# Stores of prepared values, queries and keys moved from SyncE's DMA queue to ScalarE's

**Trace summary.** The page is one execution under the profiler, slowest core; times in us unless marked ns, Lnnn a source line. Parts: engine busy times, 40 slices in busy tenths (PEclk is TensorE's granted clock), DMA queues, the critical chain, the costliest instruction groups (busy, mean ns, idle before and its releaser), DMA issues.

```text
span 1309.4 us, 23314 instructions
## 1 busy us (share of the span) xinstructions
PE 1289.6 (98%) x7532; PEld 816.1 (62%) x7532; DVE 760.5 (58%) x1459; ACT 746.1 (57%) x987; POOL 187.5 (14%) x336
## 2 busy tenths in 40 slices
PE   8998999999999999999999999999999999999996
PEld 6665333333333333333788888888888888888885
DVE  6997174737373744345863846728557375483733
ACT  5777999999999999999322212213232122221311
POOL 4676030303121211122000000000000000000000
PEclk9998999999999999999999999999999999999998
DMA  5679744444454444330120100201102001020000
GB/s 190 230 252 262 221 122 133 122 121 133 112 141 134 119 122 126 93 101 5 44 55 1 52 14 5 59 0 48 16 0 64 0 32 32 0 60 4 17 1 18
DMA packets 96405, 106.81 MB, mean 82 GB/s; under 512 B 43584, under 2 KB 57792, under 8 KB 94912
## 3 DMA queue, kind: packets, MB, share of 16 engines
q1 hardware_dynamic: 95744, 105.59, 28.7%
q10 hardware_dynamic: 576, 0.15, 0.0%
HBM read 68.45 MB, written 33.55 MB: 78 GB/s over the span
## 4 chain that ended last, share of the span: by engine, by line
PE 89%; DVE 5%; issue 2%; DMA 2%; SPq 1%; ACT 1%; DVEq 0%; ACTq 0%
PE psum L1629 49%; PE psum L1191 18%; PE psum L1168 13%; PE psum L667 4%; PE psum L1326 2%; PE psum L672 2%; DVE den L1245 2%; PE psum L648 1%; DMA qk_parts<-lo 1%; SPq L727 1%; DVE staged L1258 1%; DMA KT<-qk_parts 1%; PE psum L640 1%; DVE Wr L1256 0%; DMA X<-x 0%
## 5 line engine op out<-in xcount | busy, mean ns | idle before, releaser
L1150 ACT ACTIVATE probs<-psum 128x1024 f32<-128x1024 f32 x544 | 499.6, 1279 | 4.1 <-PE psum L1168 3.9
L1191 PE MATMUL psum<-probs,V 128*32 128x512 f32 (+3 forms) x2560 | 305.4, 541 | 0.0
L1168 PEld LDWEIGHTS psum<-QT,KT 64*128 64x128 f32 x1280 | 108.5, 185 | 237.9 <-ACT probs L1150 190.6
L1707 ACT ACTIVATE temp<-psum,S_scales 128x512 f32<-128x512 f32 x128 | 86.6, 688 | 269.9 <-PE psum L1629 250.9
L1629 PE MATMUL psum<-ha_s,Wr 128*128 128x512 f32 x1024 | 235.1, 391 | 0.0
L1168 PE MATMUL psum<-QT,KT 64*128 64x512 f32 (+3 forms) x1280 | 230.4, 434 | 4.5 <-ACTq L1143 2.1
L1629 PE MATMUL psum<-hb_s,Wr 128*128 128x512 f32 x1024 | 233.4, 389 | 0.0
L1629 PEld LDWEIGHTS psum<-ha_s,Wr 128*128 128x128 f32 x1024 | 192.2, 188 | 40.1
L1629 PEld LDWEIGHTS psum<-hb_s,Wr 128*128 128x128 f32 x1024 | 192.2, 188 | 39.9
L1120 POOL TENSOR_SCALAR_AFFINE_SELECT probs<-probs 128x256 f32<-128x256 f32 x256 | 105.7, 434 | 368.4 <-ACT probs L1150 360.6
L1727 DVE CAST ha_s<-temp 128x512 fp32r<-128x512 f32 x128 | 54.6, 427 | 145.6 <-ACT temp L1707 143.4
(11 more groups left out here) (103 smaller groups left out, 887.9 us busy)
## 6 DMA issues: line engine op xcount, KB each, us to landing
KT<-qk_parts SPq DMA_DIRECT2D x256, 64.0 KB, 2.9
QT<-qk_parts SPq DMA_DIRECT2D x256, 64.0 KB, 2.5
staged<-wffn SPq DMA_DIRECT2D x11, 1024.0 KB, 5.5
v_all<-vst SPq DMA_DIRECT2D x8, 1024.0 KB, 5.3
qk_parts<-hi SPq DMA_DIRECT2D x16, 512.0 KB, 5.0
qk_parts<-lo SPq DMA_DIRECT2D x16, 512.0 KB, 6.0
V<-v_all SPq DMA_DIRECT2D x32, 256.0 KB, 3.2
x_in<-x SPq DMA_DIRECT2D x9, 512.0 KB, 3.9
```

The lines of the kernel that those rows point to most:

```text
L1150: nc.scalar.activation(probs[turn_of(u, i, NPB)][:, 0:n], p_s[turn_of(u, i, NSB)][:, 0:n], ACT.Exp).then_inc(probs_ready, 1)
L1168: ins = pe.matmul(p_s[turn_of(u, i, NSB)][:, n * QW + c:n * QW + c + w], KT[rows, h // 2, kb * P:(kb + 1) * P], QT[rows, h // 2, qt * QW + ...
L1191: ins = pe.matmul(p_o[order % 2][h * STRIP:(h + 1) * STRIP, q0:q0 + w], V[:, kb, h, :], probs[turn_of(u, i, NPB)][:, n * QW + c:n * QW + c ...
L1707: nc.scalar.activation(dst, bank[n % NBK][:], ACT.Gelu, scale=S[:, layer, m:m + 1]).then_inc(h23_ready, 1)
```

**Starting point.**

| what | value |
|---|---|
| time, median of 3 runs | 1310.12 us (1309.19 to 1311.15) |
| the profiled execution's own time, its span | 1311.17 us, 1309.4 us |
| busy share of the span: PE, DVE, ACT, POOL | 98%, 58%, 57%, 14% |
| 60 to 100 us: PE, DVE, ACT busy, granted clock | 40.00, 37.62, 28.46 us, 1.00 |
| 100 to 125 us: PE, ACT busy, granted clock | 21.51, 17.46 us, 0.96 |
| 125 to 135 us: PE, ACT busy, granted clock | 9.85, 8.82 us, 0.58 |
| 145 to 300 us: ACT busy | all of it |
| four DMA issues of ScalarE at 1.16 to 3.03 us | 0.43, 0.45, 0.45, 0.45 us |
| five stores of one piece, issued behind loads from 105.24 to 110.31 us | 5.07 us |
| ACT rms waiting for DVE ms, 25 to 150 us | 23.6 us in 28 waits |

**Reference program.**

```python
h = layernorm(x)
q, k, v = h @ Wq, h @ Wk, h @ Wv                 # 16 heads of 16
q, k = rope(rmsnorm(q, q_norm_w)), rope(rmsnorm(k, k_norm_w))
a = softmax(q @ k.T / 4 + causal) @ v
x = x + layernorm(a @ Wo)
h = layernorm(x)
h = silu(h @ w1.T * s1) * (h @ w2.T * s2)
h = gelu(h @ h1.T * t1);  h = gelu(h @ h2.T * t2)
out = x + layernorm(h @ w3.T * s3)
```

**Change tried.** The stores of pieces 0 to 6 are issued by ScalarE, those of a piece at the end of the third tile of the next. SyncE issues the loads of the first unit, each after a wait for its piece's stores, and then the stores of piece 7. `store_v` and `store_parts` have the same bodies as before, with the engine as an argument.

```diff
+    def store_v(eng, it):
+        keys = slice(piece_of(it) * KPQ, (piece_of(it) + 1) * KPQ)
+        units = slice(batch_of(it) * H // QH, (batch_of(it) + 1) * H // QH)
+        eng.wait_ge(v_ready, at(it, TG, TG))
+        eng.dma_start(v_all[units].rearrange("u p k e -> p u k e")[:, :, keys],
+                     vst[it % 2][:]).then_inc(v_out[it % 2], 16)
+
+    def store_parts(eng, it):
+        for part, (buf, ready) in enumerate(((hi, hi_ready), (lo, lo_ready))):
+            eng.wait_ge(ready, at(it, TG, TG))
+            for qk in range(2):
+                dst = qk_parts[part, qk, batch_of(it)].rearrange("(c p) t -> p c t", p=P)[
+                    :, :, piece_of(it) * QW:(piece_of(it) + 1) * QW]
+                eng.dma_start(dst, buf[:, it % 2, 2 * qk:2 * qk + 2, :].bitcast(F32)).then_inc(parts_out[it % 2], 16)
...
-        for it in range(NPIECE):
-            store_v(it)
-            store_parts(it)
-            if it >= NQT - 1 and it < NPIECE - 1:
-                load(it - NQT + 1)
+        for it in range(NQT):
+            load(it)
+        store_v(sp, NPIECE - 1)
+        store_parts(sp, NPIECE - 1)
...
             if n >= 2:
                 put_hi(act, n - 2)
+            if n >= TG + 2 and j == 2:
+                store_v(act, it - 1)
+                store_parts(act, it - 1)
```

More of the change, by code:

```diff
@@ L407, in sync @@
             load_x(it)
[L409 to L422, removed]
         def load(it):
```

**Outcome.** Change in run time: +2.6%.

The changed kernel takes 1345.51 us (median of 4 runs, 1340.64 to 1347.48) where the kernel before, in runs beside it, takes 1310.48 us: 35 us more, a ratio of 1.0264 with a 95% interval of 1.025 to 1.0278. It is slower, as forecast, but by more than twice the forecast 16 us, though still inside the range of 1311 to 1348 us.

A forecast was written before the change was run, and what follows sets the result against it. TensorE was taken to set the pace in the preparation, hanging directly on ScalarE, and ScalarE to bound attention, so delays reach the end. 1310 + 21 (holds) - 5 (removed waits, low clock) = 1326 us, range 1311 to 1348 us.

The forecast's parts named there:

- the forecast 16 us: Whole kernel: 21 us added by holds less 5 us of gains, from 1310 to 1326 us.
- the sign: Whole kernel: the change makes it slower, chance 0.83, against 0.10 faster and 0.07 within 0.2%.
- a hold of ScalarE between hi and xnT is passed on whole: Preparation of values, queries and keys: always-busy TensorE hangs on ScalarE's xnT copy, so any hold there delays it fully.
- The hold of one piece, taken as 3.5 less 0.5, 3.0 us, 21 us in all: Preparation: five DMA issues hold ScalarE 3.5 us, the hi cast hides 0.5; seven pieces at 3.0 add 21 us.
- Lower clock in the new gaps: Preparation: new gaps of TensorE might lower its clock and cost more; no size given.
- Waits for stores that go, 3.1 us: Late preparation: ScalarE's waits of 1.6 and 1.5 us for stores behind loads in SyncE's queue go, saving 3.1 us.
- Perhaps 2 us from the low clock at the start of attention: Stretch at 125 to 135 us, granted clock 0.58, following the late-wait gaps: perhaps 2 us of it go.
- Earlier loads gain nothing: First round's loads, issued earlier: nothing more gained, as no wait for them shows.
- 5 us of gains: Late preparation and start of attention: 3.1 us of removed store waits and perhaps 2 us of low clock, subtracted as 5.

**Why the prediction was right about the sign and wrong about the size.**

**Main cause, shown.** In the changed kernel ScalarE issues the five stores of a piece in a row, 4.8 to 5.1 us each time, between the cast of `hi` (the high part of q and k) and the next `xn` and `xnT` (the scaled tile and its turned copy). They stand ahead of `xn` in ScalarE's program, so `xn` comes 4.2 us late (24.9 us in six waits), starting 0.11 us after the last issue. TensorE, which needs it and was busy all the time from 60 to 100 us before, stands still for it (22.6 us in these six holds) and then runs its next matmuls at the lower level of its clock: four that took 1.97 us took 3.62 us. With the same stores issued by ScalarE one per tile the kernel took 1315.6 us in place of 1345.5; with all DMAs on SyncE and ScalarE held at the same place by 3.8 us of useless copies it took 1341.8 us, against 1309.8 us for the kernel before.

**That a hold of ScalarE between hi and xnT is passed on whole, and TensorE cannot catch up: right, but for some 0.4 us each time.** TensorE waits 3.78 us for xn where ScalarE was held 4.26 us, and 22.6 us in six holds of 24.9 us. With the copies in place of the issues the loss was 32 us, or 4.6 us for each of the seven holds, more than the 3.8 us of the hold itself; there, too, TensorE's matmuls were slow behind the hold, 3.02 us for the same four.

**The hold of one piece, taken as 3.5 less 0.5, 3.0 us, 21 us in all: mis-sized. This is the first step that failed.** Measured are 4.15 us (24.9 / 6), 29 us for seven. The prediction took 3.1 us from stores that had stood in two parts on SyncE, v about 8 us ahead of hi and lo of the same piece (66.43 and 74.87 us), and read a set that took 5.07 us as one that was slow because loads stood ahead of it. The changed kernel has no loads in ScalarE's queue, and a set in a row still takes 5.04 us (55.46 to 60.50). An issue is slow when several stores went out just ahead of it: in the bursts 0.38 to 0.41 us for the first and 1.1 to 1.4 us for each of the last three, and 0.38 to 0.48 us for all but two when they are issued tile by tile. SyncE had shown it before the change, with no loads in the way: the pair of hi took 0.89 us, the pair of lo behind it 1.85 us. So the five stores in a row of the kernel before, 5.07 us, were the figure to use.

**Lower clock in the new gaps, named as a risk and put at nothing in the sum: the largest term that was missed.** With TensorE kept busy in six of the gaps by idle transposes the granted clock stayed at 1.00 up to the last burst and the time fell from 1345.5 to 1336.1 us. That is about 9 us.

**Waits for stores that go, 3.1 us: they are gone, but no gain in time is to be seen.** None of ScalarE's waits for a landing store is left. But TensorE had been busy around the first of them, 1.5 us, in 14.92 of the 15 us from 100 to 115 us, so it could give back next to nothing. The second, 1.6 us until 118.74 us, came ahead of 2.05 us in which TensorE stood before its first scores; that gap is now 4.56 us, behind the last burst.

**Perhaps 2 us from the low clock at the start of attention: wrong.** The stretch is still there: its granted clock is 0.63 in ten microseconds from 2.1 us after the first exponential; before it was 0.58 there. The last burst, at 147.95 to 152.75 us, stands ahead of it now.

**Earlier loads gain nothing: the prediction's reason stands, since no wait for them showed.** They can cost, though. Put early into SyncE's one queue, with all stores left there too, they gave 1321.4 us: a piece's 22 DMAs took that queue 16.1 us, more than the 13.5 us in which a piece is computed, and ScalarE waited 8.8 us for late stores of v. The two queues of the changed kernel do remove that; it is the burst that costs far more.

**The sum by what was measured.** TensorE's own time closes the account. The windows from 20 us to the first exponential, before and then after (columns: the stretch, its length, busy time of PE, PEld, DVE, ACT and POOL with instruction counts, granted TensorE clock, share of the DMA engines, GB/s), read

```profile
20.00:122.90 102.90, 99.97 (x416) 63.65 (x416) 94.61 (x243) 71.84 (x187) 70.96 (x61) 0.98 0.69 220
20.00:156.40 136.40, 108.00 (x412) 67.38 (x412) 94.60 (x243) 73.20 (x186) 70.79 (x61) 0.90 0.59 199
```

TensorE is busy 8.0 us longer for about the same matmuls, at a lower mean clock, and idle 28.4 us in place of 2.9, 25.5 us more. Together these are the 33.5 us by which attention starts later. Of the idle time 22.6 us are the waits for xn behind six bursts and 2.5 us the longer wait ahead of the first scores (4.6 us for 2.1). Against this the forecast had 21 us for the holds, nothing for the clock, and 5 us of gains of which none shows here.

The Trainium skill, page "DMA: Bandwidth & Descriptors", section "Issuing engines are not separate DMA queues", says that issuing from several engines only saves the sequencer's time to initiate a DMA, "which is usually small relative to the DMA itself". This case fits the second half, as an issue of hi or lo on ScalarE takes 0.5 to 1.4 us and its DMA some 6 us to land, and yet it shows that small is not cheap: the time to initiate moved from SyncE, where little waited for it, to ScalarE, where 4.9 us of it per piece cost more than everything else in the change. The Trainium skill, page "Perfetto Trace Analysis", section "DMA Instruction — HWDGE (DVE, Sync)", has the profiled span of an issue end when the sequencer is free for its next instruction; the trace agrees, with xn starting 0.11 us behind the end of the last issue.

**What to carry to other kernels.**

In this case a DMA issue was work of the engine whose queue it stood in. Before moving one to a computing engine, find in the timeline what comes behind it there, who waits for that, and whether that one has idle time. Cost a burst by a burst and not by single issues; here the third and later ones took about three times as long as the first, and one issue per tile took away 29 of the 35 us. If the bottleneck is TensorE, add to each new gap what the lower clock costs behind it, about 1.6 us here for gaps of some 4 us. And count a removed wait as a gain only where the engine that sets the pace stood still for it.

**What the runs showed of the hardware that was not expected.**

Issues in a row were slowed to about the pace of the data. In the changed kernel the windows around a burst (columns as above) read

```profile
36.00:38.00 2.00, 2.00 (x9) 1.23 (x8) 1.80 (x4) 0.98 (x3) 1.21 (x2) 1.00 0.05 19
38.00:42.00 4.00, 0.47 (x5) 0.23 (x3) 1.37 (x5) 0.12 (x1) 2.32 (x2) 1.00 1.02 378
42.00:46.00 4.00, 3.47 (x6) 1.52 (x7) 2.73 (x7) 3.05 (x8) 0.71 (x1) 0.63 1.03 381
```

The DMA engines are full, at 378 GB/s, while the last issues stand at about 1.3 us for 512 KB each, which is 403 GB/s if 512 KB are 524,288 bytes. It looks as if an issue then waits for room that the stores ahead of it free; that was not isolated, and single stores, at 0.38 us for nearly all, only fit it. The granted clock, too, was 1.00 in the four microseconds in which TensorE mostly stood (0.47 us busy) and 0.63 in the four after, when it worked again: the price of this gap was paid behind it.
